# Narrow attention in half-rounds of two heads: score banks split into two buffers, high parts made in one step

### What does this kernel compute?

```python
q = (x @ Wq + bq).reshape(B, T, H, D)
kv_latent = jax.nn.gelu(x @ Wkd + bkd, approximate=False)
lat = kv_latent[..., :L] + kv_latent[..., L:]
kv = lat @ Wku + bku
k = kv[..., :C].reshape(B, T, H, D)
v = kv[..., C:].reshape(B, T, H, D)
attn = jnp.einsum('bqhd,bkhd->bhqk', q, k) * scale
attn = jnp.where(causal, attn, -jnp.inf)
attn = jax.nn.softmax(attn, axis=-1)
out = jnp.einsum('bhqk,bkhd->bqhd', attn, v).reshape(B, T, C)
return out @ Wo + bo
```

### What was edited?

A window now has eight half-rounds (`HALVES`), each with two heads' scores. Heads 0 and 1 use two banks of `s_ps` and heads 2 and 3 the other two, so that a half-round's scores wait for the reduction of the half-round before the last one. There are eight reductions of half the width per group. Each half-round has one transposed unit, right behind its scores; `times_v` comes in every second one. The high part (q or k plus bias, kept only in the low blocks) is made by ScalarE from PSUM in one step with a scale of 0 or 1 per row, and VectorE subtracts it from the PSUM sum; before, ScalarE made the plain sum and then a rounded copy. The projection of k, into the same bank, now waits for VectorE's step on q.

```diff
-                def scores(g, r):
-                    i = tile_of(r)
-                    if r == 0:
+                def scores(g, k):
+                    i, n = tile_of(k // 2), g * HALVES + k
+                    if k == 0:
                         pe.wait_ge(*q_made(g + 1))
                         pe.wait_ge(*k_made(g + 1))
-                    if g or r:
-                        pe.wait_ge(*neg_max(g * Q + r))
-                    for h in range(4):
+                    if n >= 2:
+                        pe.wait_ge(*neg_max(n - 1))
+                    for h in range(4)[pair_of(k)]:
                         pe.matmul(s_ps[:, h, 0:keys(i)], q_p[rows(h), g % 3, tile(i)], k_p[rows(h), g % 3, 0:keys(i)],
                                   start=True, stop=True, tile_position=(32 * h, 0))
...
                 def project_k(g):
-                    pe.wait_ge(*q_plain(g + 1))
+                    pe.wait_ge(*q_made(g + 1))
...
                 def window(w):
-                    for r in range(Q):
-                        u = 2 * r - 1 if r else UNITS - 1
-                        gt = w - 1 if r else w - 2
+                    for k in range(HALVES):
+                        gt, u = (w - 1, k - 1) if k else (w - 2, UNITS - 1)
                         if w < NG:
-                            scores(w, r)
+                            scores(w, k)
                         if 0 <= gt < NG:
                             scores_t(gt, u)
-                        if r == 0 and 1 <= w <= NG:
+                        if k == 0 and 1 <= w <= NG:
                             turn_max(w - 1)
                         if w < NG:
-                            mask_scores(w, r)
-                        if r == 1 and w + 1 < NG:
+                            mask_scores(w, k)
+                        if k == 1 and ends_batch(w):
+                            turn_ctx((w - 6) // GROUPS, w)
+                        if k == 2 and w + 1 < NG:
                             pe.wait_ge(*max_placed(w))
                             if ends_batch(w):
                                 pe.wait_ge(*ctx_turned((w - 6) // GROUPS + 1))
                             project_q(w + 1)
-                        if r == 2 and w + 1 < NG:
+                        if k == 4 and w + 1 < NG:
                             project_k(w + 1)
-                        if r == 3 and 0 <= w - 2 < NG:
+                        if k == 6 and 0 <= w - 2 < NG:
                             turn_back(w - 2, w)
-                        gv, c = (w - 2, r + 1) if r < 3 else (w - 1, 0)
-                        if 0 <= gv < NG:
+                        if k == 7 and ends_batch(w):
+                            project_out((w - 6) // GROUPS, w)
+                        gv, c = (w - 2, k // 2 + 1) if k < 7 else (w - 1, 0)
+                        if k % 2 and 0 <= gv < NG:
                             times_v(gv, c)
-                        if 0 <= w - 1 < NG:
-                            scores_t(w - 1, 2 * r)
...
-                    act.activation(q_f[:], x_ps[:], ACT.Identity, bias=qb_s[:, in_batch(g):in_batch(g) + 1])\
-                        .then_inc(q_plain.sem, 1)
-                    act.wait_ge(*q_plain(g + 1))
-                    act.copy(q_h[:], q_f[:]).then_inc(q_high.sem, 1)
...
+                    act.activation(q_h[:], x_ps[:], ACT.Identity, scale=low_s[:, 0:1],
+                                   bias=qb_low[:, in_batch(g):in_batch(g) + 1]).then_inc(q_high.sem, 1)
...
-                    dve.scalar_tensor_tensor(q_p[:, g % 3, :], q_h[:].bitcast(F32), minus_s[:, 0:1], q_f[:], ALU.mult,
-                                             ALU.add).then_inc(q_made.sem, 1)
+                    dve.scalar_tensor_tensor(q_p[:, g % 3, :], x_ps[:], qb_s[:, in_batch(g):in_batch(g) + 1],
+                                             q_h[:].bitcast(F32), ALU.add, ALU.subtract).then_inc(q_made.sem, 1)
...
-                    dve.tensor_reduce(nm[:, i, 0::32], s_ps[:, :, 0:keys(i)], AX_X, ALU.max, negate=True)\
-                        .then_inc(neg_max.sem, 1)
+                    dve.tensor_reduce(nm[:, i, 64 * (k % 2):64 * (k % 2) + 64:32], s_ps[:, pair_of(k), 0:keys(i)], AX_X, ALU.max,
+                                      negate=True).then_inc(neg_max.sem, 1)
```

More of the change, by code:

```diff
@@ L857, in wide_attention, with narrow_attention @@
                b_cleared=CLEARS)
-def narrow_attention(core, layer, lat, wq, bq, wk, bk, minus, wo, bo):
+def narrow_attention(core, layer, lat, wq, bq, wk, bk, low, wo, bo):
     nc = core.nc
@@ L865, in narrow_attention @@
     NG, KK, UNITS = B * GROUPS, wk.shape[1], 2 * Q
-    (loaded, cleared, out_scaled, x_biased, q_full, k_full, q_plain, k_plain, q_high, k_high, q_made, k_made, s_full, neg_max,
+    (loaded, cleared, out_scaled, x_biased, q_full, k_full, low_bias, q_high, k_high, q_made, k_made, s_full, neg_max,
      max_turned, max_placed, probs_full, probs, masked, o_full, o_copied, t_full, sums_inverse, ctx_ready, ctx_t_full,
      ctx_turned, y_full, x_added) = (signal(core, n) for n in (
-         "loaded", "b_cleared", "out_scaled", "x_biased", "q_full", "k_full", "q_plain", "k_plain", "q_high", "k_high",
+         "loaded", "b_cleared", "out_scaled", "x_biased", "q_full", "k_full", "low_bias", "q_high", "k_high",
          "q_made", "k_made", "s_full", "neg_max", "max_turned", "max_placed", "probs_full", "probs", "masked", "o_full",
@@ L877, in narrow_attention @@
         wq_s, wk_s = tmp("wq_all", [P, GROUPS, P]), tmp("wk_all", [P, GROUPS, P])
-        qb_s, kb_s, minus_s = tmp("qb_all", [P, GROUPS]), tmp("kb_all", [P, GROUPS]), tmp("minus_low", [P, 2])
+        qb_s, kb_s, low_s = tmp("qb_all", [P, GROUPS]), tmp("kb_all", [P, GROUPS]), tmp("low_rows", [P, 2])
+        qb_low, kb_low = tmp("qb_low", [P, GROUPS]), tmp("kb_low", [P, GROUPS])
         wo_sb, wog = tmp("wo_sb", [P, P]), tmp("wo_gated", [P, B, P])
@@ L881, in narrow_attention @@
         ident_r = tmp("ident_r", [P, P], F32R)
-        q_f, k_f = tmp("q_plain", [P, S]), tmp("k_plain", [P, S])
         q_h, k_h = tmp("q_high", [P, S], F32R), tmp("k_high", [P, S], F32R)
@@ L900, in narrow_attention @@
         pair_of = lambda u: slice(u % 2 * 2, u % 2 * 2 + 2)
+        HALVES = 2 * Q
         ends_batch = lambda w: w >= 6 and (w - 3) % GROUPS == GROUPS - 1
@@ L910, in _ @@
                 sp.dma_start(kb_s[:], bk).then_inc(loaded.sem, 16)
-                sp.dma_start(minus_s[:], minus).then_inc(loaded.sem, 16)
+                sp.dma_start(low_s[:], low).then_inc(loaded.sem, 16)
                 sp.wait_ge(*rows_cleared(1))
@@ L955, in project_k, with mask_scores @@
                 def project_k(g):
-                    pe.wait_ge(*q_plain(g + 1))
+                    pe.wait_ge(*q_made(g + 1))
                     pe.matmul(x_ps[:], wk_s[:, in_batch(g), :], lat[:, batch(g) * S:(batch(g) + 1) * S], start=True,
                               stop=True).then_inc(k_full.sem, 1)
-                def scores(g, r):
-                    i = tile_of(r)
-                    if r == 0:
+                def scores(g, k):
+                    i, n = tile_of(k // 2), g * HALVES + k
+                    if k == 0:
                         pe.wait_ge(*q_made(g + 1))
                         pe.wait_ge(*k_made(g + 1))
-                    if g or r:
-                        pe.wait_ge(*neg_max(g * Q + r))
-                    for h in range(4):
+                    if n >= 2:
+                        pe.wait_ge(*neg_max(n - 1))
+                    for h in range(4)[pair_of(k)]:
                         pe.matmul(s_ps[:, h, 0:keys(i)], q_p[rows(h), g % 3, tile(i)], k_p[rows(h), g % 3, 0:keys(i)],
                                   start=True, stop=True, tile_position=(32 * h, 0))
-                def mask_scores(g, r):
-                    i = tile_of(r)
-                    for h in range(4):
+                def mask_scores(g, k):
+                    i = tile_of(k // 2)
+                    for h in range(4)[pair_of(k)]:
                         mm = pe.matmul(s_ps[:, h, tile(i)], core.ident_bf[:], core.mask[:], start=False, stop=True,
@@ L978, in turn_max @@
                 def turn_max(g):
-                    pe.wait_ge(*neg_max((g + 1) * Q))
+                    pe.wait_ge(*neg_max((g + 1) * HALVES))
                     pe.wait_ge(*ctx_ready(max(g - 1, 0)))
@@ L1014, in turn_back @@
                     pe.wait_ge(*ctx_ready(g))
-                    pe.wait_ge(*k_plain(min(w + 2, NG)))
+                    pe.wait_ge(*k_made(min(w + 2, NG)))
                     pe.wait_ge(*max_placed(min(w, NG)))
@@ L1075, in _, with high_of_q @@
             def _(act):
-                def parts_of_q(g):
+                def high_of_q(g):
                     act.wait_ge(*q_full(g + 1))
@@ L1079, in parts_of_q, with high_of_k @@
                         act.wait_ge(*q_made(g))
-                    act.activation(q_f[:], x_ps[:], ACT.Identity, bias=qb_s[:, in_batch(g):in_batch(g) + 1])\
```

(63 more changed lines are left out.)

### What does the profiler show before the change?

How to read it: one execution, slowest core, us unless ns; L and a number is a source line. 1 busy time by engine, 2 the same in 40 slices (tenths; PEclk the granted TensorE clock), 3 DMA queues, 4 the chain that set the end, 5 groups by cost and what they waited for, 6 DMA issues and landing times. The chain is left out here.

```text
span 2503.7 us, 33055 instructions
## 1 busy us (share of the span) xinstructions
PE 1985.7 (79%) x10220; PEld 1285.8 (51%) x10220; DVE 1638.9 (65%) x2978; ACT 1249.0 (50%) x2204; POOL 976.1 (39%) x1594
## 2 busy tenths in 40 slices
PE   6699999976998687886699996399769999974062
PEld 5355555544776333333477763278545555544061
DVE  3478787756998344442799984499647777755133
ACT  3466666635787345443455553255546666642030
POOL 0566666642221322222212200044057777750515
PEclk8799999997999668665899996599879999995586
DMA  3122222112110000000211000044012222220262
GB/s 118 24 29 28 30 28 31 27 21 77 68 59 1 8 1 1 1 1 12 77 56 56 25 1 3 28 141 155 27 27 32 33 33 33 33 28 1 73 183 64
DMA packets 119853, 104.79 MB, mean 42 GB/s; under 512 B 23740, under 2 KB 103287, under 8 KB 119543
## 3 DMA queue, kind: packets, MB, share of 16 engines
q1 hardware_dynamic: 116376, 94.61, 16.1%
q0 software_dynamic: 3328, 8.33, 1.0%
HBM read 74.36 MB, written 11.80 MB: 34 GB/s over the span
## 5 line engine op out<-in xcount | busy, mean ns | idle before, releaser
L756 ACT ACTIVATE probs_t<-p_ps 128x512 f32<-128x512 f32 (+3 forms) x512 | 257.9, 517 | 205.6 <-PE p_ps L655 190.3
L795 DVE TENSOR_REDUCE neg_max<-s_ps 128x1 fp32r<-128x512 f32 (+3 forms) x512 | 296.3, 579 | 75.6 <-PE s_ps L638 47.0
L1676 DVE TENSOR_TENSOR a_low_e<-weighed_e,a_high_e 128x512 fp32r<-128x512 f32 (+1 forms) x324 | 268.7, 829 | 0.3
L666 PE MATMUL o_ps<-probs_t,v 128*64 128x512 f32 (+3 forms) x1024 | 234.4, 537 | 1.9 <-POOL probs_t L559 1.9
L1617 ACT CAST a_high_e<-weighed_e 128x512 fp32r<-128x512 f32 (+1 forms) x324 | 199.3, 615 | 52.1 <-DVE weighed_e L1671 50.7
L79 PE MATMUL up_ps<-h_high_e,w_high_e 128*128 128x512 f32 (+1 forms) x520 | 209.8, 403 | 19.5 <-DVE h_low_e L1700 19.1
L651 PE MATMUL p_ps<-q_parts,k_parts_a 128*128 128x512 f32 (+3 forms) x512 | 219.3, 428 | 2.2 <-ACT probs_t L756 2.2
L1403 POOL TENSOR_TENSOR w_high_e<-w_slot_e,zeros 128x256 fp32r<-128x256 f32 (+3 forms) x49 | 74.6, 1523 | 364.2 <-PE up_ps L81 213.2
L81 PE MATMUL up_ps<-h_high_e,w_low_e 128*128 128x512 f32 (+1 forms) x520 | 207.1, 398 | 0.0
L80 PE MATMUL up_ps<-h_low_e,w_high_e 128*128 128x512 f32 (+1 forms) x520 | 206.6, 397 | 0.0
L635 PE MATMUL s_ps<-k_parts_a,q_parts 128*128 128x512 f32 (+3 forms) x512 | 188.0, 368 | 12.2 <-DVE z_inverse L809 11.5
(11 more groups left out here) (315 smaller groups left out, 4574.3 us busy)
## 6 DMA issues: line engine op xcount, KB each, us to landing
g_slot_e<-g_rows SPq DMA_DIRECT2D x66, 512.0 KB, 3.8
h_feat<-z_inverse SPq DMA_DIRECT2D x512, 32.0 KB, 2.7
slots_in<-zeros SPq DMA_DIRECT2D x8, 512.0 KB, 7.4
wq_slot<-l_wq SPq DMA_DIRECT2D x64, 64.0 KB, 2.3
wk_slot<-l_wk SPq DMA_DIRECT2D x64, 64.0 KB, 1.9
w_slot_e<-l_w SPq DMA_DIRECT2D x16, 256.0 KB, 2.8
se_xb<-slots_in SPq DMA_DIRECT2D x16, 256.0 KB, 3.4
se_w<-l_w SPq DMA_DIRECT2D x16, 256.0 KB, 3.8
```

The lines of the kernel that those rows point to most:

```text
L666: mm = pe.matmul(o_ps[half(h), g % 2, seen(c)], core.v[:, batch(g) * Q + c, f:f + DV], pt[:, j % 4, c, seen(c)], start=c == 0, stop=c == Q ...
L756: act.activation(pt[:, j % 4, i, seen(i)], p_ps[:, i % 2, seen(i)], ACT.Exp).then_inc(probs.sem, 1)
L795: dve.tensor_reduce(nm[:, j % 2, i:i + 1], s_ps[:, i % 2, 0:keys(i)], AX_X, ALU.max, negate=True)\
L1676: dve.tensor_tensor(a_lo[:, u % 4, :], a_f[:, u % 4, :], a_hi[:, u % 4, :].bitcast(F32), ALU.subtract)\
```

### How fast was the old version?

| what | before |
|---|---|
| measured, median of 3 | 2495.05 us |
| the profiled execution, its own time | 2505.36 us |
| its span | 2503.7 us |
| mean granted TensorE clock | 0.854 of full speed |
| PE busy | 1985.7 us (79%) |
| DVE busy | 1638.9 us (65%) |
| ACT busy | 1249.0 us (50%) |
| reductions of the scores, L1159 | 64, 95.4 us |
| exponentials, L1099 | 128, 90.1 us |

### What was expected?

The prediction took TensorE to bound the changed stage. It took 37 us off for its waits and 4 us back for new waits, 33 us off in sum, giving 2462 us with a range of 2425 to 2492 us.

### Did it help?

Change in run time: -2.5%.

The changed kernel takes 2431.85 us (median of 4, 2429.67 to 2435.69) against 2493.94 us before (median of 4): 62 us less, a ratio of 0.9747 with a 95% interval of 0.9719 to 0.9775. The profiled executions are one run each, 2505.36 us before and 2429.67 us after, so the traces differ by about 76 us; 70 of them lie in the changed stage (its last addition to x starts at 1160.7 us before and at 1092.0 us after, and its first scores at 845.6 and 846.5 us). The profiled execution of the kernel before had a mean clock of 0.854; in 22 other executions of that kernel it was 0.856 to 0.869. So the traces show a little more of the clock than the medians do.

The account below looks back on a forecast made before the run.

Parts of the forecast that it names:

- its idle time was to be won: In the changed stage TensorE idles 26.8 of 140 us, about 19%, or 55 us over the stage, which better order can win.
- 37 us off for waits: TensorE's waits in the stage: nearly all of 21.5 us for reductions plus 16 us of those for exponentials would go.
- 21.5 us for the reductions: The next scores' traced wait for a reduction; with two score buffers nearly all of it should go.
- 48.3 us for the exponentials: The transposed units' traced wait for exponentials; about a third, 16 us, should go through even spacing and fewer ScalarE copies.
- the first term: The scores' wait for reductions: nearly all of 21.5 us was expected to go.
- the second: The transposed units' wait for exponentials: about a third of 48.3 us, 16 us, was expected to go.
- I count no gain of clock: TensorE's granted clock in the stage was assumed to bring no time off.
- 16 us of waits: The third of the units' 48.3 us wait for exponentials expected to go, by even spacing and two fewer ScalarE copies per group.
- The prediction's strongest way to the other side: Granted clock stays at its lower level through the stage while new waits eat the gain: about 2510 us; slower: 0.10.
- The extra reductions: Four more reductions per group on VectorE, 0.65 us per group, 10 us in all, on an engine half idle.
- The 4 us taken back: Added waits: k's projection for VectorE's step on q, and `times_v` no longer filling the maxima's placing; 4 us for both.

### Why was the prediction right, and which term it missed?

**The main cause.** The 62 us has two causes of about the same size: TensorE's granted clock, which the forecast counted at nothing, and a group that is shorter at the same clock because TensorE waits less. In the changed stage the granted clock was 0.70 before (860 to 1070 us) and 0.90 after. That the clock alone moves the time was shown by adding work: with 112 extra matmuls put into TensorE's waits of the old kernel, its order and waits untouched, the clock of the stage rose to 0.86 and the kernel went from 2492.13 to 2479.59 us, although at a clock of 0.92 its group took 16.17 us and the old kernel's 15.98. That the new order is shorter by itself shows at nearly one clock: a group took 18.77 us at 0.68 before and 16.04 us at 0.71 after.

**How large each share is.** This is an estimate from rows. In mid-stage a group of the old order took 21.11 us at a clock of 0.50 and 15.98 us at 0.92, one of the new order 16.04 us at 0.71 and 12.83 us at 1.00. On a straight line through each pair the old order takes 18.7 us at 0.70 and 16.2 at 0.90, the new one 16.1 and 13.9. Of the 4.7 us per group the clock has 2.2 to 2.5 and the order 2.3 to 2.5, depending on which is counted first. Sixteen groups make 76 us, as much as lies between the two traced executions; the old kernel's traced execution had a lower clock than its others, so the clock's part of the measured 62 us may be smaller. A second reading goes by the mean clock over the whole kernel, which the change raised from about 0.861 to 0.882. In 22 executions of the old kernel a straight line gives 1.2 us per thousandth of it, which makes 25 us; in ten of another order, with every second unit behind the multiplication by v and extra matmuls in the waits, it is 1.85 us from the slowest to the fastest, which makes 39 us.

**Right: TensorE bounds the stage, and its idle time was to be won.** The prediction took 37 us off for waits and gave 4 back, and about half of 62 us is what the order brought. TensorE's idle time fell from 38.6 to 14.9 us in 210 us, while 1,373 matmuls ran there instead of 1,032; scaled to the stage's 1,520 matmuls that is about 57 us against 16.5, so some 40 of the 76 us between the traces are idle time that went. How the 37 us was split was wrong, and that the sum came out is luck. Both of its waits were read from rows of weight loads, which overlap running matmuls. Nearly all of 21.5 us for the reductions was to go and a third of 48.3 us for the exponentials; in the same 270 us the array itself waited 14.7 and 32.1 us. In 210 us its waits for exponentials fell from 25.6 to 3.2 us and those for reductions from 11.5 us to almost nothing, so the first term was put too high and the second too low. The weight loads' wait for the reductions is still there (16.6 us in 210 before, 22.6 after), and the array no longer waits with it.

**Wrong: "I count no gain of clock."** This step failed, and it is why the forecast of 2462 us was 30 us too high. The profile had the sign of it: at 0.85 of the clock TensorE did 395 matmuls in 70 us and at 0.67 only 344. The prediction used the clock only as the way in which the time might end slower. That 2431.85 us still lies inside the range of 2425 to 2492 us, 7 us from its lower end, is the width of the range; no step of the working led there. The Trainium skill describes the pattern for another kernel in "TensorE: Matmul & The Clock Gate", section "A second HAM failure mode: psum-queue depth-cycling": when TensorE goes idle for short moments between groups of matmuls often enough, the clock swings between its two levels. This trace agrees: before, no wait of TensorE's in the stage exceeded 1.9 us, and 15 us stretches went from 0.50 to 1.00 and back.

**Mis-sized: the one-step high parts.** They were counted as a share of 16 us of waits. Alone, on the old order (with VectorE's steps on q and k one round earlier), they brought the kernel to 2462.22 us from 2491.94. The clock of the stage was then 0.86, and the group was shorter too: 15.50 us at 0.89, where the old order's line gives 16.3. On the new order, leaving them out cost 13 us by the medians (2445.09 against 2431.85), which is not clear of noise. The parts alone (30 us) and the half-rounds without them (47 us) add up to more than the whole. That both push the clock towards the same upper level would explain it, but wasn't shown.

**Which part of the half-rounds carries them.** Both are needed. With one unit per half-round but the score buffers used one after the other, the kernel took 2474.73 us: the clock was 0.83, and its group took 15.3 to 15.9 us at 0.89, where the old order's line gives 16.3 and the new one's 14.0. With both buffers but every second unit put back behind the multiplication by v, it took 2526.06 us, slower than before any change: idle only 23.9 us of 210, clock 0.61, and a group of 15.94 us at 0.92, as long as before the change. Extra matmuls in the waits of that last order took 32 us off again (2494.15 us), so a good part of its loss was clock. The prediction's strongest way to the other side, the low clock through the whole stage at about 2510 us, is nearly what this one move of the units did.

**Minor terms.** The extra reductions cost VectorE what was estimated (2 x 1.218 us for 2.282 us, and 2 x 0.425 us for 0.693 us) and stayed off the path. The 4 us taken back was about right: TensorE waited 2.7 us in 210 for the placed maxima and 0.4 us for VectorE's step on q.

**Open.** What the clock reacts to was not settled. It isn't TensorE's busy share as the profile shows it: with every second unit late (2526.06 us) that was 89% at a clock of 0.61, and with the one-step parts alone (2462.22 us) 80% at 0.86. The busy share itself moves with the clock: a group of the old order was busy for 18.77 of 21.11 us at 0.50 and for 11.57 of 15.98 us at 0.92. Why the late placing holds the clock down wasn't isolated.

### What carries over to other kernels?

In a stage that TensorE bounds with short waits, read the granted clock beside the busy share, in stretches that hold the same work, and compare their lengths at each level: here a group of the old order took 21.11 us at 0.50 and 15.98 us at 0.92, a larger step than the 2.3 to 2.5 us that the reordering brought at one clock. A change that evens out TensorE's work can earn twice, once for the wait and once for the clock, and one that removes idle time can still lose if the clock falls. A few matmuls without effect, put into the waits, are a quick test of whether the clock is what is missing.

### What did the runs show of the hardware that was not expected?

- More work made a kernel faster: 112 matmuls with weights of zero took the old kernel from 2492.13 to 2479.59 us, with the clock of the stage going from 0.70 to 0.86.
- The least idle of three orders was the slowest: 23.9 us idle of 210 at a clock of 0.61 took 2526.06 us, 38.6 us at 0.70 took 2492.13 us, and 45.5 us at 0.83 took 2474.73 us.
- The same instructions on the same chip spread over 30 us (2473.80 to 2503.38 us in ten executions) in step with the mean clock, 0.881 to 0.865.
- In the kernel before, a group took 21.11 us at a clock of 0.50 and 15.98 us at 0.92: the clock was 84% higher and the group only 24% shorter, and TensorE's idle time in it grew from 2.3 to 4.4 us.
